# Expert weights loaded inside the joint stage, and three kinds of transfers issued by GpSimd

**Trace summary.** How to read it: one execution, slowest core, us unless ns; L and a number is a source line. 1 busy time by engine, 2 the same in 40 slices (tenths; PEclk the granted TensorE clock), 3 DMA queues, 4 the chain that set the end, 5 groups by cost and what they waited for, 6 DMA issues and landing times. The chain is left out here.

```text
span 1626.7 us, 29208 instructions
## 1 busy us (share of the span) xinstructions
PE 1453.0 (89%) x10052; PEld 749.9 (46%) x10053; DVE 1157.5 (71%) x1730; ACT 843.1 (52%) x1709; POOL 754.5 (46%) x516
## 2 busy tenths in 40 slices
PE   5998999999999999999669999874699999999996
PEld 3552222222222222222234545443488888888885
DVE  4758999999999999997155776416365665655653
ACT  2332888888888888888414555420123222222221
POOL 1004999999973410020000111010278878887784
PEclk8998999999999999999877898655699999999998
DMA  4568454564536531220255765446523332333330
GB/s 124 194 199 235 139 157 144 169 220 133 180 102 191 150 72 35 85 68 14 80 118 114 156 140 140 80 102 265 208 51 55 57 57 50 55 54 55 53 57 14
DMA packets 134134, 185.86 MB, mean 114 GB/s; under 512 B 30504, under 2 KB 96489, under 8 KB 133531
## 3 DMA queue, kind: packets, MB, share of 16 engines
q1 hardware_dynamic: 102107, 117.19, 26.6%
q0 software_dynamic: 31856, 67.45, 16.5%
q10 hardware_dynamic: 80, 0.03, 0.0%
HBM read 108.97 MB, written 72.54 MB: 112 GB/s over the span
## 5 line engine op out<-in xcount | busy, mean ns | idle before, releaser
L1187 DVE TENSOR_REDUCE sa_half_maxs<-sa_psm 128x2 f32<-128x1024 f32 x512 | 603.8, 1221 | 18.7 <-PE sa_psm L1041 10.7
L1171 ACT ACTIVATE sa_p<-sa_pss 128x512 f32<-128x512 f32 x1024 | 529.2, 605 | 76.8 <-PE sa_pss L1092 76.7
L1092 PE MATMUL sa_pss<-sa_q,sa_k 49*128 49x512 f16 x1024 | 312.1, 385 | 13.1 <-ACT sa_p L1171 6.3
L2360 ACT ACTIVATE moe_h<-moe_psh,moe_b 128x256 f32<-128x256 f32 x312 | 122.2, 475 | 332.0 <-PE moe_psh L2297 332.0
L1107 PE MATMUL sa_pso<-sa_p,sa_v 128*32 128x512 f32 x2048 | 275.4, 610 | 0.2 <-ACT sa_p L1171 0.2
L1041 PE MATMUL sa_psm<-sa_k,sa_q 48*128 48x512 f16 x1024 | 257.3, 389 | 8.7 <-DVE sa_half_maxs L1187 8.1
L1092 PEld LDWEIGHTS sa_pss<-sa_q,sa_k 49*128 49x128 f16 x1024 | 77.8, 94 | 323.0 <-ACT sa_p L1171 265.7
L1470 POOL TENSOR_TENSOR x_o2T<-x_o2T,x_r2T 128x1024 f32<-128x1024 f32 x8 | 18.8, 2348 | 337.3 <-DMA x_r2T<-dram_ca_recips 337.3
L2295 PE MATMUL moe_psh<-moe_hh,w_high 128*128 128x256 f16 x624 | 171.8, 275 | 1.5 <-DVE moe_hl L2377 1.5
L2296 PE MATMUL moe_psh<-moe_hl,w_high 128*128 128x256 f16 x624 | 171.7, 275 | 0.0
L2297 PE MATMUL moe_psh<-moe_hh,w_low 128*128 128x256 f16 x624 | 171.7, 275 | 0.0
(11 more groups left out here) (209 smaller groups left out, 1981.5 us busy)
## 6 DMA issues: line engine op xcount, KB each, us to landing
sa_w_stage<-in_w POOLq DMA_DIRECT2D x32, 512.0 KB, 5.1
dram_sa_v<-qkv_v_sb SPq DMA_DIRECT2D x8, 1024.0 KB, 5.3
dram_sa_qk_parts<-qkv_part SPq DMA_DIRECT2D x16, 512.0 KB, 6.6
sa_v<-dram_sa_v SPq DMA_DIRECT2D x16, 512.0 KB, 6.5
dram_w_high<-sa_w_high POOLq DMA_DIRECT2D x32, 256.0 KB, 2.9
dram_w_low<-sa_w_low POOLq DMA_DIRECT2D x32, 256.0 KB, 3.4
dram_sa_raw<-sa_o SPq DMA_DIRECT2D x4, 2048.0 KB, 10.7
w_high<-dram_w_high SPq DMA_DIRECT2D x16, 512.0 KB
```

The costliest lines, as they stand in the source:

```text
L1092: pe.matmul(ps_s[place % SBANKS][:], k_st[u][rows, j0 + j, kt * kp:(kt + 1) * kp], q_st[u][rows, j0 + j, half * HALF:(half + 1) * HALF], s ...
L1171: act.activation(probs[n % PSLOTS][h][:], ps_s[place % SBANKS][:], ACT.Exp, scale=float(DH) ** -0.5).then_inc(read, 1)
L1187: dv.tensor_reduce(half_maxs[U % 2][:, at % 2, :, c], ps_m[z][:], AX_X, ALU.max).then_inc(taken, 1)
```

**Timings so far.**

| what | us |
|---|---|
| time, median of 3 runs (1631.2 to 1633.85) | 1633.53 |
| the profiled execution's own time | 1628.46 |
| its span in the profile | 1626.7 |
| expert stage: first weight load issued at | 1113.42 |
| last weight load landed at | 1158.69 |
| DMA busy share, 1113.4 to 1142 | 0.98 |
| DMA busy share, 1060 to 1080 | 0.26 |
| TensorE busy, 1142 to 1158.7 | 5.36 of 16.70 |

**Task.**

```python
q = _ln(latents, sa_ln_g, sa_ln_b)
x = latents + _mha(q, q, sa_in_w, sa_in_b, sa_out_w, sa_out_b)
qc = _ln(x, ca_q_ln_g, ca_q_ln_b)
kv = _ln(tokens, ca_kv_ln_g, ca_kv_ln_b)
x = x + _mha(qc, kv, ca_in_w, ca_in_b, ca_out_w, ca_out_b)
# _fuse_moe:
h = _ln(x, ln_g, ln_b)
logits = h @ rw.T + rb
vals, idx = jax.lax.top_k(logits, K)          # K = 2 of E = 8
gates = jax.nn.softmax(vals, axis=-1)
h1 = gelu(einsum('nd,efd->enf', hf, fc1_w) + fc1_b[:, None, :])
eo = einsum('enf,edf->end', h1, fc2_w) + fc2_b[:, None, :]
return x + (eo[idx, n] * gates[..., None]).sum(axis=1)
```

**Patch.** The weights' buffers get an address range in which only buffers of the joint stage lie; those that are last used early lie under the first chunks, beside a hole that holds nothing. GpSimd loads 17 of the 32 chunks in steps 8 to 10 and 6 more in step 11, each time behind its other work of that step. SyncE issues the remaining 9 at the start of the expert stage. move_o2, store_r2 and load_r2 are taken out of SyncE's program and put, with the same waits and the same transfers, into GpSimd's.

```diff
+HOLE = 16 * 512
+DEAD = 17
+STACKS = 6
...
+def weight_chunk(w_parts, n):
+    w, rest = divmod(n, 2 * E)
+    part, e = divmod(rest, E)
+    return w_parts[w][part][:, e, :]
...
 # cross_phase, SyncE
                 for t in range(STEPS):
                     refill_o1(t)
-                    move_o2(t - 3)
-                    store_r2(t - 3)
-                    load_r2(t - 3)
                     store_xhat(t - 4)
                     store_x2(t - 4)
                     store_q(t)
...
 # cross_phase, GpSimd
+                def load_weights(first, last):
+                    for n in range(first, last):
+                        w, rest = divmod(n, 2 * E)
+                        part, e = divmod(rest, E)
+                        pool.dma_start(weight_chunk(w_parts, n), w_cut[w][part][:, e, :]).then_inc(w_early, 16)
+
                 for t in range(STEPS):
                     normed_o1(t)
                     normed_o2(t - 4)
+                    move_o2(t - 3)
+                    store_r2(t - 3)
+                    load_r2(t - 3)
+                    if t == T:
+                        pool.wait_ge(xb2_ready, T)
...
+                        pool.wait_ge(q_stored, 32 * T)
+                        pool.wait_ge(r1_stored, 16)
+                    if T <= t < T + 3:
+                        load_weights((t - T) * DEAD // 3, (t - T + 1) * DEAD // 3)
+                    if t == T + 3:
+                        pool.wait_ge(scored, HEADS * T)
+                        load_weights(DEAD, DEAD + STACKS)
+                pool.wait_ge(w_early, 16 * (DEAD + STACKS))
...
 # route_program, SyncE
-            for e in range(E):
-                for w in range(2):
-                    for part in range(2):
-                        sp.dma_start(w_parts[w][part][:, e, :], w_cut[w][part][:, e, :]
-                                     ).then_inc(w_loaded, 16)
+            for n in range(DEAD + STACKS, 4 * E):
+                w, rest = divmod(n, 2 * E)
+                part, e = divmod(rest, E)
+                sp.dma_start(weight_chunk(w_parts, n), w_cut[w][part][:, e, :]).then_inc(w_loaded, 16)
...
 # route_program, TensorE
-            pe.wait_ge(w_loaded, 16 * 4 * E)
+            pe.wait_ge(w_loaded, 16 * (4 * E - DEAD - STACKS))
```

More of the change, by code:

```diff
@@ L709, in front_phase, with lasting_buffers, expert_weights @@
                               over, len(programs), early=early, fixed=fixed, **attention)
+def lasting_buffers(nc, ctx):
+    shapes = {
+        "ident": [P, P], "g_q": [P, DC], "b_q_ln": [P, DC], "g_m": [P, DC], "b_m": [P, DC], "wo2": [P, DC, D],
+        "bo2": [P, D], "bq": [P, DC], "wr": [P, DC, E], "br": [P, E], "v_sb": [CTX, BATCH, HEADS * VW]}
+    made = {n: ctx.enter_context(nc.sbuf_tensor(f"early_{n}", shape, F32)) for n, shape in shapes.items()}
+    made["k_st"] = ctx.enter_context(nc.sbuf_tensor("early_k_st", [P, HEADS // 2, BATCH * CTX], F16))
+    return made
+def expert_weights(nc, ctx):
+    w1, w2 = ([ctx.enter_context(nc.sbuf_tensor(f"w{w}_{part}", [P, E, DC * F], F16)) for part in ("high", "low")]
+              for w in (1, 2))
+    return w1, w2
 def early_buffers(nc, ctx):
@@ L715, in early_buffers @@
     shapes = {
-        "ident": [P, P], "g_q": [P, DC], "b_q_ln": [P, DC], "g_m": [P, DC], "b_m": [P, DC], "wo1": [P, DC, D],
-        "wo2": [P, DC, D], "wq": [P, DC, D], "bo1": [P, D], "bo2": [P, D], "bq": [P, DC], "wr": [P, DC, E],
-        "br": [P, E], "v_sb": [CTX, BATCH, HEADS * VW], "sums1": [P, BATCH, P], "recips1": [P, BATCH, P],
+        "wo1": [P, DC, D], "wq": [P, DC, D], "bo1": [P, D], "sums1": [P, BATCH, P], "recips1": [P, BATCH, P],
         "xb1": [P, TPB, D], "o1T": [P, DC, W], "r1T": [P, DC, W]}
-    made = {n: ctx.enter_context(nc.sbuf_tensor(f"early_{n}", shape, F32)) for n, shape in shapes.items()}
-    made["k_st"] = ctx.enter_context(nc.sbuf_tensor("early_k_st", [P, HEADS // 2, BATCH * CTX], F16))
-    return made
+    return {n: ctx.enter_context(nc.sbuf_tensor(f"early_{n}", shape, F32)) for n, shape in shapes.items()}
 def attention_program(nc, ctx, sem, block, name, heads, load, loaded, v_loaded, half_maxs, maxs, max_row, over,
@@ L1207, in _, with cross_phase @@
                     dv.reciprocal(early["recips1"][:, b, :], early["sums1"][:, b, :]).then_inc(recip_ready, 1)
-def cross_phase(nc, a, early, xb_dram, on_dram, raw1, r1, q_dram, r2, x2_dram, xhat_dram, logits):
+def weight_chunk(w_parts, n):
+    w, rest = divmod(n, 2 * E)
+    part, e = divmod(rest, E)
+    return w_parts[w][part][:, e, :]
+def cross_phase(nc, a, early, xb_dram, on_dram, raw1, r1, q_dram, r2, x2_dram, xhat_dram, logits, w_cut, w_parts):
     T = N // (TPB * P)
@@ L1242, in cross_phase @@
                                "br", "k_st", "v_sb", "sums1", "recips1"))
-        sums2 = ring(2, "sums2", [P, W // 8])
-        recips2 = ring(2, "recips2", [P, W // 8])
+        sb("hole", [P, HOLE], F16)
         xb1, o1T, r1T = ([early[n], sb(f"{n}1", shape)] for n, shape in (
@@ L1247, in cross_phase @@
         x1 = ring(2, "x1", [P, TPB, D])
-        xb2 = ring(LATE, "xb2", [P, TPB, D])
         xhat1 = sb("xhat1", [P, TPB, D])
@@ L1252, in cross_phase @@
         low = sb("low", [P, DC, W], F16)
-        q_st = ring(3, "q_st", [P, PAIRS, W], F16)
+        q_st = [None, None, None]
+        for u in (2, 0, 1):
+            q_st[u] = sb(f"q_st{u}", [P, PAIRS, W], F16)
+        sums2 = ring(2, "sums2", [P, W // 8])
+        recips2 = ring(2, "recips2", [P, W // 8])
+        xb2 = ring(LATE, "xb2", [P, TPB, D])
         maxs = ring(2, "maxs", [P, 2, PAIRS, TPB])
@@ L1289, in cross_phase @@
         l_done, logits_ready = sem("l_done"), sem("logits_ready")
+        w_early = sem("w_early")
         NORMED = T - HALVES
@@ L1395, in refill_o1 @@
                         load_r1(t + 2)
[L1397 to L1431, removed]
                 load_x(1)
@@ L1470, in normed_o2, with move_o2, store_r2, load_r2 @@
                     pool.tensor_tensor(o2T[u][:], o2T[u][:], r2T[u][:], ALU.mult).then_inc(on2_ready, 1)
+                def move_o2(t):
+                    if not here(t):
+                        return
+                    u = t % 2
+                    pool.wait_ge(o_taken, GR * (t + 1))
+                    if t >= 2:
+                        pool.wait_ge(recips2_ready, t - 1)
+                    pool.dma_start(sums2[u][:], o_sb[u][DH::VW].rearrange("h g n -> h (g n)")
+                                 ).then_inc(sums2_loaded[u], 16)
+                    if t >= 2:
+                        pool.wait_ge(y2_done, 2 * (t - 1))
+                    for h in range(HG):
+                        at = h % 2 * 64
+                        pool.dma_start(o2T[u][at:at + 64, h // 2, :], o_sb[u][h * VW:h * VW + DH]
+                                     ).then_inc(o2_moved[u], 16)
+                def store_r2(t):
+                    if not here(t):
+                        return
+                    u = t % 2
+                    pool.wait_ge(recips2_ready, t + 1)
+                    pool.dma_start(r2[t].rearrange("(p n) -> p n", p=P), recips2[u][:]).then_inc(r2_stored[u], 16)
+                def load_r2(t):
+                    if not here(t):
+                        return
+                    u = t % 2
+                    if t >= 2:
+                        pool.wait_ge(on2_ready, t - 1)
+                    pool.wait_ge(r2_stored[u], 16 * uses(t, 2))
+                    for h in range(HG):
+                        at = h % 2 * 64
+                        pool.dma_start(r2T[u][at:at + 64, h // 2, :], r2[t].rearrange(
+                            "(h a g n) -> h a g n", a=1, g=GR, n=W)[h].broadcast_to([DH, GR, W])
+                        ).then_inc(r2_loaded[u], 16)
+                def load_weights(first, last):
[3 more added lines that the diff above has]
+                        pool.dma_start(weight_chunk(w_parts, n), w_cut[w][part][:, e, :]).then_inc(w_early, 16)
                 for t in range(STEPS):
@@ L1474, in _ @@
                     normed_o2(t - 4)
+                    move_o2(t - 3)
[3 more added lines that the diff above has]
+                        pool.wait_ge(xb2_ready, T)
+                        pool.wait_ge(on1_ready, T - NORMED)
+                        pool.wait_ge(x1_ready, 2 * T)
+                        pool.wait_ge(y1_done, 2 * T)
+                        pool.wait_ge(q_done, DC * T)
+                        pool.wait_ge(t1_done, DC * T)
+                        pool.wait_ge(low_cut, DC * T)
+                        pool.wait_ge(q_stored, 32 * T)
[6 more added lines that the diff above has]
+                pool.wait_ge(w_early, 16 * (DEAD + STACKS))
             @block.tensor
@@ L2454, in build @@
         fixed = fixed_buffers(nc, ctx)
+        lasting = lasting_buffers(nc, ctx)
+        with ExitStack() as wctx:
+            w_parts = expert_weights(nc, wctx)
         with ExitStack() as xctx:
-            early = early_buffers(nc, xctx)
```

(8 more changed lines are left out.)

**Forecast.** The prediction took the gathers to decide the expert stage's start and in-order TensorE to wait for GpSimd's late products. Its terms, -4.5 + 3.7 + 2.5 + 1.5 - 1.7, summed to about +1.5 us: 1635 us, between 1627 and 1643.

**After the run.** New time over old: 1.0158, so slower.

The changed kernel takes 1654.85 us (median of 4 runs, 1652.46 to 1659.08) against 1632.37 us: a ratio of 1.0158 with a 95% interval of 1.013 to 1.0185. It is slower. The profiled execution took 1656.72 us with a span of 1654.9 us, 28.2 us more than the profiled one of before, which lay near the fast end of its runs.

A forecast was written before the change was run, and what follows sets the result against it.

The forecast's parts named there:

- The expert stage starts 4.5 us earlier on its gathers: Start of expert stage: with 23 of 32 chunks loaded earlier, gathers decide; first matmul at about 1158, 4.5 us less.
- TensorE waits 3.7 and 2.5 us for the products of the last two first projections: Last joint-stage steps: products queue behind GpSimd's loads of reciprocals; TensorE waits about 3.7 us, the step before loses about 2.5.
- A SyncE that is no longer held up gives back 1.7 us: SyncE's stores and loads of queries: no longer held up, it gives back perhaps 1.7 us.
- The last cross product is about 1.5 us later, behind six issues of weights, and no other is: End of joint stage: six weight issues of about 0.6 us against 2 us of landing, about 1.5 us more.
- The prediction's slow way: Drain steps: a full queue holds up GpSimd's issues while weights are under way, some 3 us more each; 1643 us.
- the sum on record: Expert-stage start and last joint-stage steps: -4.5 + 3.7 + 2.5 + 1.5 - 1.7, about +1.5 us, no change that matters.

**Why the prediction was wrong.**

The main cause of the measured slowdown is the order of the transfers. While SyncE issued the moves of the raw cross outputs and the stores and loads of their reciprocals, its queue held its own bulk behind this chain: stores of finished rows and of queries, loads of rows and queries. Issued by GpSimd, the chain runs beside the bulk, and GpSimd's two kinds of products (those that the first output projection reads, and the cross products that the second reads) stand in one queue with it. TensorE waited 36.6 us for GpSimd's products in the joint stage, against 6.9 before. With the moves alone on GpSimd and all weights loaded late, the kernel is slower by a ratio of 1.0137; with the weights alone moved, the ratio is 0.9998. With SyncE made to wait with its bulk until the reciprocals have landed, and the product for the first projection put ahead of the chain in GpSimd's order, all else still issued by GpSimd, the ratio goes from 1.0158 to 1.0028.

Point by point:

- **The expert stage starts 4.5 us earlier on its gathers.** Right: from the first gather to the first expert matmul it took 13.14 us before and 8.46 after, 4.7 less. The routing kept its 36.1 us, as predicted. That the size is so near is in part luck: from the last gather's issue to the second transposes it took 2.6 us where 2.1 was assumed, and from there to the matmul 1.0 where 1.5 was.
- **TensorE waits 3.7 and 2.5 us for the products of the last two first projections.** These products stand behind the loads of reciprocals in GpSimd's queue. The mechanism was right, the size was not: 7.4 and 6.8 us. The terms left the loads of reciprocals where SyncE had issued them, 3.72 us after their store; on GpSimd it was 7.01 us in the later of the two steps.
- **A SyncE that is no longer held up gives back 1.7 us.** This is the step that failed, and its sign was wrong; no run shows the 1.7. It took the bulk that SyncE had held behind the chain to cost the chain nothing when both run at once. The hold was what kept 512 KB stores of rows out of the way of a 32 KB store on which the next product waits. Freed, SyncE issues them at about the same moment: from the store's issue to that of the loads it took 3.87 us in the one block without row stores and 6.06 to 7.19 in the seven with them, against 3.36 to 4.61 before. With SyncE made to wait for the reciprocals again it was 3.03 to 4.15, and the ratio fell from 1.0158 to 1.0089. The Trainium skill, page "DMA: Bandwidth & Descriptors", section "Issuing engines are not separate DMA queues", says that transfers started by the scalar, sync or GpSimd engine run on the same 16 DMA engines and interleave there; these traces agree, with the numbers just given.
- **The last cross product is about 1.5 us later, behind six issues of weights, and no other is.** In fact TensorE waited for cross products six times, 22.4 us in all, against 6.9 before: 15.5 us more. With the product for the first projection put ahead of the chain in GpSimd's order, and nothing else changed, its two waits were gone, but 34.0 us were left for cross products and the ratio was 1.0083: the chain itself was late, and TensorE met it sooner. With the weights alone moved, the six issues put the last second projection 3.7 us later.
- **Not foreseen: the end of the stage.** GpSimd's drain at the barrier (the instruction with which it closes a stage) took 8.48 us and kept the routing back by 4.4 us more than before. The prediction's slow way, held-up issues of GpSimd, did not happen: the weights' issues stayed at 0.5 to 0.6 us each.

In the profiled executions the terms come out as -4.7, +14.2 (first projections), +15.5 (cross products) and +4.4 us (stage's end), 29.4 in all, where the first expert matmul was 27.2 us later; the sum on record had -4.5, +6.2, +1.5 and -1.7.

What the parts cost: 0.9998 for the weights alone and 1.0137 for the moves alone make 1.0135 together; the change has 1.0158 (1.013 to 1.0185), so the rest is hardly clear of noise. The drain is a likely source of it, as it hides behind the last projections when the moves are alone (it ended at 1133.3, before the last logits at 1144.5) and begins only after the weights have landed when both are there. With the order repaired, the ratio was 1.0028, and 1.0015 (0.9997 to 1.0033) when GpSimd's drain was also started before the weights had landed; how far what is left has the same cause is open.

**What to carry to other kernels.**

An in-order queue that issues both small transfers on the critical path and bulk is also a scheduler: before a chain is moved to another engine's queue, list what stood behind it and what will now run beside it. If the chain must move, the old queue needs a wait that keeps its bulk back, and compute on the new queue that doesn't depend on the chain belongs ahead of it. What looked like relief for the first queue is a cost wherever the chain's end is what the bottleneck waits for.

**What the runs showed of the hardware.**

GpSimd's drain at the end of the joint stage grew with the transfers that GpSimd had issued in that stage: about 0.1 us beyond its last product with none (2.44 us, of which 2.34 were the product), 1.94 us with 23, 6.7 us with 80 and 8.48 us with 103, the same 8.477 us in four kernels, while SyncE's took 0.013 us. That is 82 to 84 ns for each transfer in this stage; what sets this price is open, as the drain of the first stage took 7.09 us after 155 transfers, 46 ns each. Nor did it end before GpSimd's own transfers had landed: begun 15 us before the last weight's landing, it took 19.29 us and ended 4.3 us after it. It can be hidden for the most part by ending GpSimd's program early (the routing then started 2.7 us after the last logits and not 8.5), and it costs in full when GpSimd itself waits there for its last transfer.
